# First attention of a gated cross-attention kernel: a batch laid over three steps in place of two, with new orders on all four engines

**Trace summary.** The page is one execution under the profiler, slowest core; times in us unless marked ns, Lnnn a source line. Parts: engine busy times, 40 slices in busy tenths (PEclk is TensorE's granted clock), DMA queues, the critical chain, the costliest instruction groups (busy, mean ns, idle before and its releaser), DMA issues. The chain is left out here.

```text
span 1152.5 us, 36599 instructions
## 1 busy us (share of the span) xinstructions
PE 947.2 (82%) x13140; PEld 655.4 (57%) x13185; DVE 780.5 (68%) x1951; ACT 685.1 (59%) x1339; POOL 652.6 (57%) x938
## 2 busy tenths in 40 slices
PE   0478788787878787888674998999958999999997
PEld 0456566665666665666451554555535666666665
DVE  5767667575757575776373786788646777777775
ACT  2257667565756565776261775677645666666654
POOL 3556556564656464666253676778863555555554
PEclk9889999998989898999695999999978999999999
DMA  7610000000000000000000000000000000000000
GB/s 192 166 31 12 12 11 11 10 11 9 11 12 11 10 11 10 11 9 5 1 1 14 15 21 21 6 16 26 6 2 1 11 11 2 9 9 9 9 10 11
DMA packets 36915, 22.10 MB, mean 19 GB/s; under 512 B 20470, under 2 KB 32300, under 8 KB 36780
## 3 DMA queue, kind: packets, MB, share of 16 engines
q1 hardware_dynamic: 35116, 18.85, 6.3%
q10 hardware_dynamic: 1664, 1.25, 0.4%
HBM read 12.74 MB, written 2.10 MB: 13 GB/s over the span
## 5 line engine op out<-in xcount | busy, mean ns | idle before, releaser
L632 POOL TENSOR_TENSOR prob_lo<-prob,prob_hi 128x512 f16<-128x512 f32 x128 | 148.3, 1159 | 158.4 <-ACT prob_hi L690 124.4
L1814 POOL TENSOR_TENSOR g_s<-g,g_s 128x512 f16<-128x512 f32 x128 | 145.5, 1158 | 140.9 <-ACT g_s L1847 140.9
L1360 POOL TENSOR_TENSOR pr_lo<-pr,pr_hi 128x512 f16<-128x512 f32 x128 | 144.2, 1159 | 75.0 <-ACT pr_hi L1427 75.0
L689 ACT ACTIVATE prob<-bank 128x512 f32<-128x512 f32 x128 | 76.4, 596 | 95.8 <-PE bank L933 93.3
L1946 DVE SCALAR_TENSOR_TENSOR g<-bank,cols,silu 128x512 f32<-128x512 f32 x128 | 94.0, 748 | 42.0 <-ACT silu L1840 22.8
L1840 ACT ACTIVATE silu<-bank,cols 128x512 f32<-128x512 f32 x128 | 86.8, 684 | 59.3 <-PE bank L117 58.4
L1426 ACT ACTIVATE pr<-bank 128x512 f32<-128x512 f32 x128 | 80.1, 626 | 40.3 <-PE bank L1648 40.3
L1847 ACT ACTIVATE g_s<-g 128x512 f16<-128x512 f32 x128 | 79.8, 628 | 33.1 <-DVE g L1946 21.3
L115 PE MATMUL bank<-zT,up 128*128 128x512 f16 x256 | 97.8, 382 | 0.0
L116 PE MATMUL bank<-zT,up 128*128 128x512 f16 x256 | 97.8, 382 | 0.0
L117 PE MATMUL bank<-zT,up 128*128 128x512 f16 x256 | 97.6, 381 | 0.0
(11 more groups left out here) (293 smaller groups left out, 3432.4 us busy)
## 6 DMA issues: line engine op xcount, KB each, us to landing
ctx_in<-ctx SPq DMA_DIRECT2D x32, 64.0 KB, 1.8
ctxT<-xcT SPq DMA_DIRECT2D x32, 64.0 KB, 2.0
q_slots<-q_all SPq DMA_DIRECT2D x32, 64.0 KB, 1.9
x_out<-acc SPq DMA_DIRECT2D x8, 256.0 KB, 2.3
w_s<-L_ffn_W SPq DMA_DIRECT2D x1, 1024.0 KB, 10.1
k_groups<-k_all SPq DMA_DIRECT2D x32, 32.0 KB, 1.9
wq_s<-L_xattn_w_q SPq DMA_DIRECT2D x1, 512.0 KB, 4.2
wk_s<-L_xattn_w_k SPq DMA_DIRECT2D x1, 512.0 KB, 5.3
```

What stands on the lines that cost most here:

```text
L632: pool.tensor_tensor(prob_lo[:, par, :], prob[:, par, :], prob_hi[:, par, :], ALU.subtract).then_inc(problo_done, 1)
L1360: pool.tensor_tensor(pr_lo[:, g, :], pr[:, g, :], pr_hi[:, g, :], ALU.subtract).then_inc(c_lo, 1)
L1814: pool.tensor_tensor(g_s[:, e % 2, c, 1, :], g32[:, c, :], g_s[:, e % 2, c, 0, :], ALU.subtract).then_inc(g_lo, 1)
```

**Starting point.**

- time, median of 3 (lowest, highest): 1151.92 us (1151.45, 1153.13)
- time of the profiled execution: 1154.26 us
- its span: 1152.5 us
- granted TensorE clock, mean: 0.942
- busy: TensorE (PE), VectorE, ScalarE, GpSimd: 947.2, 780.5, 685.1, 652.6 us
- TensorE's weight loads (PEld, beside PE): 655.4 us
- first attention: first and last product with v start at: 74.9 and 552.7 us

**Task.**

```python
x = x + tanh(g_xattn[0]) * L0_xattn(layernorm(x), ctx, ctx, w_q, w_k, w_v, w_o)

def L0_xattn(query, key, value, w_q, w_k, w_v, w_o):
    q, k, v = (split_heads(a @ w) for a, w in ((query, w_q), (key, w_k), (value, w_v)))
    attn = softmax(einsum('bhqd,bhkd->bhqk', q, k) * 64 ** -0.5, axis=-1)
    out = einsum('bhqk,bhkd->bhqd', attn, v)
    return merge_heads(out) @ w_o
```

**Modification.** No instruction of the steady state is added or removed. The six projections are made in the order q0, k0, q1, k1, v0, v1 (before: q0, k0, v0, q1, k1, v1). In step b, TensorE makes the scores of both halves of batch b but the products with v of its first two groups alone; the products of groups 2 and 3, and all four turns of the output, come in step b + 1, where before only the product of group 3 and the turns of groups 2 and 3 did. The exponentials of groups 2 and 3 move to step b + 1 too. Parts of the previous, the current and the next batch alternate on all engines, the normalization for `turn` is made one step earlier, and an extra step with only ends of the last batch stands behind the loop. The diff, whole but for lines that are only blank:

```diff
--- before.py
+++ after.py
@@ -582,7 +582,7 @@
             ROUGH, PROJ, SCORE = (bank[0], bank[3]), (bank[1], bank[2]), (bank[4], bank[5])
             TURN, OUTB, PVB = bank[0], bank[7], bank[6]
             HALF = [slice(D0 * i, D0 * i + D0) for i in range(2)]
-            UNITS = {"q0": 0, "k0": 1, "v0": 2, "q1": 3, "k1": 4, "v1": 5}
+            UNITS = {"q0": 0, "k0": 1, "q1": 2, "k1": 3, "v0": 4, "v1": 5}
             QK = {"q0": 0, "k0": 1, "q1": 2, "k1": 3}
             QUADS = (B - 4) // 4
@@ -637,23 +637,25 @@
                     pool.tensor_tensor(v_s[:, par, 1, hs, 0:D0], v32[:, j, :].rearrange("p (h d) -> p h d", d=D0),
                                        v_s[:, par, 0, hs, 0:D0], ALU.subtract).then_inc(v_lo, 1)
-                def step(b, par, after=True):
+                def step(b, par, first=False):
+                    if not first:
+                        group(G * b - 2, 0)
+                    lo_v(b, par, 0)
+                    if not first:
+                        group(G * b - 1, 1)
                     lo_v(b, par, 1)
                     group(G * b, 0)
                     group(G * b + 1, 1)
-                    if after:
-                        lo_v(b + 1, 1 - par, 0)
-                    group(G * b + 2, 0)
-                    group(G * b + 3, 1)
-                lo_v(0, 0, 0)
-                step(0, 0)
+                step(0, 0, first=True)
+                step(1, 1)
                 with pool.Fori(0, B // 2 - 1) as i:
                     for j in range(2):
-                        step(2 * i + 1 + j, 1 - j)
+                        step(2 * i + 2 + j, j)
                         wait_beside(pool, stat_done, 2 * i + 1 + j)
                         layer_norm(pool, 1, 2 * i + j, 2 * i + j, 1)
-                step(B - 1, 1, after=False)
+                group(G * B - 2, 0)
+                group(G * B - 1, 1)
                 for b in (B - 2, B - 1):
                     pool.wait_ge(stat_done, b + 1)
                     layer_norm(pool, 1, b, b, 1)
@@ -696,50 +698,56 @@
                     act.activation(oT[:, 0, first:first + 3:2, :],
                                    OUTB[:, 0:2 * P].rearrange("p (c q) -> p c q", q=P), ACT.Copy).then_inc(oturn_hi, 1)
-                def step(b, par, kept=0, first=False, after=2):
+                def step(b, par, kept=0, first=False, after=3):
                     a, ap = b + 1, 1 - par
-                    exps(b, 0)
+                    if not first:
+                        exps(b - 1, 2)
+                    if after >= 0:
+                        keep_v(b, par, 1)
+                    if not first:
+                        exps(b - 1, 3)
+                    if after >= 1:
+                        hi_qk(a, ap, "q0")
+                    if not first:
+                        hi_o(b - 1, 0)
+                    if after >= 1:
+                        hi_qk(a, ap, "k0")
+                    if after >= 0:
+                        exps(b, 0)
+                    if not first:
+                        hi_o(b - 1, 1)
+                    if after >= 1:
+                        hi_qk(a, ap, "q1")
+                    if after >= 0:
+                        exps(b, 1)
+                    if after >= 1:
+                        hi_qk(a, ap, "k1")
                     if not first:
                         hi_o(b - 1, 2)
+                    if after >= 2:
+                        hi_turned(b + 2, par, kept)
                     if after >= 1:
-                        hi_qk(a, ap, "q0")
-                        hi_qk(a, ap, "k0")
-                    exps(b, 1)
+                        keep_v(a, ap, 0)
                     if not first:
                         hi_o(b - 1, 3)
-                    if after >= 1:
-                        keep_v(a, ap, 0)
-                    exps(b, 2)
-                    if after >= 2:
-                        hi_turned(b + 2, par, kept)
-                    exps(b, 3)
-                    if after >= 1:
-                        hi_qk(a, ap, "q1")
-                        hi_qk(a, ap, "k1")
-                    hi_o(b, 0)
-                    if after >= 1:
-                        keep_v(a, ap, 1)
-                    hi_o(b, 1)
                 hi_turned(0, 0)
                 hi_qk(0, 0, "q0")
                 hi_qk(0, 0, "k0")
-                act.wait_ge(blanks_ready, 3)
-                keep_v(0, 0, 0)
                 hi_qk(0, 0, "q1")
                 hi_qk(0, 0, "k1")
                 hi_turned(1, 1)
-                keep_v(0, 0, 1)
+                act.wait_ge(blanks_ready, 3)
+                keep_v(0, 0, 0)
                 step(0, 0, 16, first=True)
                 with act.Fori(0, QUADS) as i:
                     for j in range(1, 5):
                         step(4 * i + j, j % 2, 32 * i + 16 * (j // 2) + 16)
-                step(B - 3, 1, 16 * (B // 2 - 1))
+                step(B - 3, 1, 16 * (B // 2 - 1), after=2)
                 step(B - 2, 0, after=1)
                 step(B - 1, 1, after=0)
-                hi_o(B - 1, 2)
-                hi_o(B - 1, 3)
+                step(B, 0, after=-1)
             @block.vector
             def _(dve):
@@ -800,38 +808,45 @@
                     dve.wait_ge(res_done, b + 1)
                     dve.bn_stats(stat[:, bass.ds(b, 1), :], xs[:, bass.ds(b, 1), :]).then_inc(stat_done, 1)
-                def step(b, par, first=False, after=2):
+                def step(b, par, first=False, after=3):
                     a, ap = b + 1, 1 - par
-                    if after >= 2:
-                        normalize(b + 2)
                     if not first:
-                        norm(b - 1, 3)
-                        lo_o(b - 1, 2)
+                        norm(b - 1, 2)
+                        lo_o(b - 1, 0)
                     if after >= 1:
                         lo_qk(a, ap, "q0")
                         lo_qk(a, ap, "k0")
                         maxima(a, 0, 0)
+                    if not first:
+                        norm(b - 1, 3)
+                        lo_o(b - 1, 1)
+                    if after >= 1:
+                        lo_qk(a, ap, "q1")
                         maxima(a, 0, 1)
+                    if after >= 0:
+                        norm(b, 0)
+                    if not first:
+                        lo_o(b - 1, 2)
+                    if after >= 2:
+                        lo_turned(b + 2, par)
+                    if after >= 1:
+                        lo_qk(a, ap, "k1")
+                    if after >= 3:
+                        normalize(b + 3)
                     if not first:
                         lo_o(b - 1, 3)
-                    norm(b, 0)
-                    norm(b, 1)
-                    if after >= 2:
-                        lo_turned(b + 2, par)
-                    if not first:
-                        residual(b - 1)
-                        statistics(b - 1)
-                    if after >= 1:
-                        lo_qk(a, ap, "q1")
-                        lo_qk(a, ap, "k1")
-                    lo_o(b, 0)
                     if after >= 1:
                         maxima(a, 1, 0)
                         maxima(a, 1, 1)
-                    norm(b, 2)
+                    if after >= 0:
+                        norm(b, 1)
+                    if not first:
+                        residual(b - 1)
                     if after >= 1:
                         keep_peak(a, ap)
-                    lo_o(b, 1)
+                    if not first:
+                        statistics(b - 1)
                 normalize(0)
                 lo_turned(0, 0)
@@ -840,10 +855,11 @@
                 lo_qk(0, 0, "k0")
                 dve.wait_ge(blanks_ready, 3)
                 maxima(0, 0, 0)
+                lo_qk(0, 0, "q1")
                 maxima(0, 0, 1)
-                lo_qk(0, 0, "q1")
+                lo_turned(1, 1)
                 lo_qk(0, 0, "k1")
-                lo_turned(1, 1)
+                normalize(2)
                 maxima(0, 1, 0)
                 maxima(0, 1, 1)
                 keep_peak(0, 0)
@@ -851,14 +867,10 @@
                 with dve.Fori(0, QUADS) as i:
                     for j in range(1, 5):
                         step(4 * i + j, j % 2)
-                step(B - 3, 1)
+                step(B - 3, 1, after=2)
                 step(B - 2, 0, after=1)
                 step(B - 1, 1, after=0)
-                norm(B - 1, 3)
-                lo_o(B - 1, 2)
-                lo_o(B - 1, 3)
-                residual(B - 1)
-                statistics(B - 1)
+                step(B, 0, after=-1)
             @block.tensor
             def _(pe):
@@ -876,17 +888,11 @@
                     if name == "q0":
                         pe.wait_ge(turn_lo, a + 1)
-                        ahead(pe, qk_lo, 4 * a)
+                        ahead(pe, v_kept, 2 * a - 1)
                     elif name == "k0":
                         ahead(pe, v_kept, 2 * a)
```

(71 more changed lines are left out.)

**After the run.** The kernel now needs 7.8% less time.

The changed kernel takes 1064.03 us (median of 4, 1055.51 to 1069.43) where the kernel before takes 1152.53 us (1151.45 to 1154.26): a ratio of 0.9224, 95% interval 0.9162 to 0.9287, or 88 us less. Executions of the changed kernel lie up to 14 us apart, so a few us between two of its variants say little. The profiled execution took 1069.43 us with a span of 1067.5 us, at a mean granted clock of 0.936 (before 0.942).

The account below looks back on a forecast made before the run. The prediction took TensorE, the fullest engine but partly idle, to bound the stage. From 1151.9 us it took off 29 us of recovered waits and added 4 us of drain: 1127 us, 80% range 1100 to 1155.

Parts of the forecast that it names:

- TensorE bounds the stage, with idle time in it: In the attention stage, TensorE, fullest at 81% busy, sets the time; about 2.9 us of each 15.4 us batch is idle.
- The stall of 21.6 us in six at each loop turn stays: At L928, once per four-step loop turn, TensorE stalls with nothing waited for; 0.8 us per batch, expected to be kept.
- The orders put other work of TensorE between producer and consumer: In TensorE's list, `rough`, `v0` and `times_v` no longer closely follow what they wait for; no work is removed.
- A bit over half of the 52 us of waits comes back, as VectorE's queue now holds more single waits: TensorE's waits for VectorE and ScalarE, about 52 us over 32 batches: 29 us expected back, the rest discounted for VectorE's in-order queue.
- What waits cost is the idle time named in the rows, 1.6 us per batch: TensorE's waits for `o_s`, `keys`, `peak` and `queries`: 42.2 us in 26 batches, 1.6 us each.
- The drain costs 4 us: Behind the loop, the last batch's two groups of exponentials, subtractions and products take an extra step: 4 us once.
- The strongest way to the other side: VectorE's new order makes every part wait in line, and the waits only move: On VectorE, each part waits for the slowest; 0.3 us more per batch plus the drain give 1165 us; chance of slower 0.19.

**Why the direction was right and the size was not.**

The cause of the 88 us is that TensorE, which runs its list in order, no longer waits for the other engines inside the loop. In three loop turns of the kernel before it waited 21.3 us at five places (for `o_s`, `keys`, `peak`, `queries`, `peakT`); in three turns of the changed kernel the only listed idle time is the stall at each turn, 9.2 us, and no other idle time is over 0.1 us. A turn of four batches fell from 62.2 to 50.6 us with the same instructions at the same granted clock of 0.95. With the layout over three steps, on all four engines, but the old order of projections the kernel took 1079 us, 73 of the 88 us; with the new order of projections alone, in two steps, it took 1160 us, slightly more than before. The order is worth its other 15 us only on top of the layout, where it removes the last wait (0.48 us per batch for `oT`).

Point by point, as the prediction put it:

- *TensorE bounds the stage, with idle time in it.* Right. With its time filled, its own work now sets the period: with 0.45 us less of it per batch (one of the three products of the output projection left out) the changed kernel took 1053 us, 11.5 us less, though a loop turn shrank by 1.0 of the 1.8 us only. A rival, that the chain through GpSimd's 1.16 us subtraction set the period, fell for the kernel before: with that subtraction halved it took 5 us less. In the changed kernel that chain is the next limit. With TensorE's work so cut, its product with v started 0.10 us after the subtraction's end in nine of twelve batches; uncut, 0.17 us or more after it. The Trainium skill, page "TensorE: Matmul & The Clock Gate", section "Wait — 56ns, not 53.3ns?", gives about 55.6 ns from start to start for warm matmuls of 128 columns; the trace agrees, with 56 ns in the output projection.
- *The stall of 21.6 us in six at each loop turn stays.* Right, or nearly: 3.6 us each before, 3.2 us after. It costs more than its idle time in both kernels. Behind each 3 to 4 us of stall the granted clock was 0.50 (1.2 GHz) for a while: in the kernel before from 206.0 to 209.3 us, in the changed one from its first matmul at 180.68 us up to 183.50 us. In that latter stretch matmuls of 128 columns followed each other after 0.107 us where they do after 0.056 us at full clock; an estimated 1.3 us per turn.
- *The orders put other work of TensorE between producer and consumer.* Right, and this is the mechanism. One reading in it is off: `v0` waits, before and after, for the subtraction of the unit two places ahead of it; what changed is how much work lies between.
- *A bit over half of the 52 us of waits comes back, as VectorE's queue now holds more single waits.* Wrong: this step failed, and it is the first of two mis-sized terms. All of it came back. The discount rested on no row. Slack can be measured: VectorE's 0.42 us product, done twice ahead of the first normalization of a batch, cost 0.3 us per batch in the kernel before and at most 0.1 us in the changed one. The room is short, though: an added operation of 1.25 us ahead of the same normalization brought 0.98 us of wait per batch into the changed kernel and made it 30 us slower.
- *What waits cost is the idle time named in the rows, 1.6 us per batch.* Wrong, the second mis-sized term. It left out a fifth wait, for `peakT`; with it the named waits are 1.8 us per batch (21.3 us in 12). And idle time of TensorE is counted from the modelled end of its last matmul. Three turns lost 36.1 us, of which the named waits are 21.3 and busy time is 12.3 us (153.5 to 141.2), 1.0 us per batch, though the number of matmuls, 2604, is the same. Its weight loads, busy 118.8 and 117.3 us, show that this was no work. The Trainium skill says on the page "Perfetto Trace Analysis", in the section "Tensor Engine Instruction (MATMUL, LD_WEIGHTS)", that TensorE's end time is computed from the size of the instruction and not observed; here the records of 128 columns last 0.22 us and follow each other after 0.056 us, so they overlap in a full stream and stick out into a wait.
- *The drain costs 4 us.* Not far off, as a whole. From the last `peakT` matmul to the start of the last statistics of this attention it is 13.1 us before (545.7 to 558.8) and 13.8 us after (459.1 to 472.9), 0.7 us more. But at the loop's 2.9 us per batch, 32 batches would have gained 93 us, and the kernel gained 88: filling and draining together kept back some 5 us, which is less than executions differ by.
- *The strongest way to the other side: VectorE's new order makes every part wait in line, and the waits only move.* It did not happen to the change, but it did to a smaller one: with only the projections reordered, the wait for `keys` went (5.6 us in three turns) and 7.6 us of others came.

Put together from the two traces, 21.3 us of waits and 12.3 us of busy time in 12 batches are 2.8 us per batch, 90 us over 32; the sum of the prediction held 29. With the whole 52 us of waits in place of 29 it would have given 1104 us, still 40 us above what was measured: those 40 us are mostly the waits' hidden tails. The lower end of its range, 1100 us, left them out.

What stays open: which part of the layout (the late products with v, the late turns of the output, or the late exponentials) does most, as they were not tried one by one; how much new orders alone could give in two steps, where one move of VectorE's gave 13 us and the new order of projections lost 8; and whether the changed kernel gains from GpSimd doing its layer norm behind the subtraction that the product with v needs.

**What to carry to other kernels.**

When one in-order engine is the fullest and waits briefly at many places in a loop, do not take TensorE's recoverable time from the idle time beside its matmuls alone: each short wait also hides a tail in the busy time (here 0.22 us less 0.056 us). Add the tails wait by wait, and check the result on whole loop turns. Put work of another batch between producer and consumer until no named wait is left; one wait taken away nearly alone was worth 13 us here, all of them together 88. Then look which input now arrives last: here it is GpSimd's subtraction, which is only some 0.07 us short of being waited for. Before discounting such a gain, look for the wait that would stay, and measure the slack with one operation of known length.

**What the runs showed of the hardware that was not expected.**

The addition of two 128 x 256 f32 tiles from SBUF on VectorE was estimated at 0.3 to 0.45 us and took 881 ns in the kernel before and 1254 ns in the changed one (medians), while a product of the same size out of PSUM took 424 ns in both. In the changed kernel with that addition (timeline, start and length):

```profile
303.31 1.16 POOL L633 TENSOR_TENSOR prob_lo<-prob,prob_hi 128x512 f16<-128x512 f32 x1 [1.03 <-PE bank L117]
...
303.49 1.25 DVE L803 TENSOR_TENSOR pad<-xs 128x256 f32<-128x256 f32 x1
```

GpSimd's `prob_lo` had begun at 303.31 us and ended at 304.47 us, and the addition ended at 304.74 us, 0.27 us later: its record covers the whole rest of GpSimd's operation. All 64 of these additions in the two traces began beside a subtraction on GpSimd and ended 0.28 us after it. The median lengths differ as the rests do: 0.60 us of GpSimd's `v_s` in the kernel before, 0.97 us of its `prob_lo` in the changed one. The Trainium skill, page "SBUF — State Buffer", section "SBUF: two separate sides", has a port pair shared by VectorE and GpSimd, an exclusive lock held for a whole instruction, which a VectorE operation with two SBUF inputs needs; by that rule the addition stands blocked until GpSimd is done, and the trace agrees.
